# Last attention tile reordered, unread products in waits, experts read ahead: one fused adapter, attention and expert layer

**Trace summary.** How to read it: one execution, slowest core, us unless ns; L and a number is a source line. 1 busy time by engine, 2 the same in 40 slices (tenths; PEclk the granted TensorE clock), 3 DMA queues, 4 the chain that set the end, 5 groups by cost and what they waited for, 6 DMA issues and landing times.

```text
span 536.0 us, 8766 instructions
## 1 busy us (share of the span) xinstructions
PE 482.9 (90%) x2845; PEld 411.1 (77%) x2845; DVE 335.6 (63%) x656; ACT 189.6 (35%) x413; POOL 261.9 (49%) x280
## 2 busy tenths in 40 slices
PE   6999999998899999999999999777599999999950
PEld 3888888886886989898897979774378887888730
DVE  3433232246688989999989898966488543444416
ACT  1322232214333333333333334432177544444320
POOL 2676701115596444443646455555235554555550
PEclk9899999999699999999999999988799999999985
DMA  8987799999721020101030305877666655666559
GB/s 283 312 277 240 256 280 340 339 340 354 212 79 42 0 51 1 39 1 42 2 83 0 83 2 150 328 230 255 222 169 104 101 101 92 101 103 100 89 78 296
DMA packets 67391, 82.78 MB, mean 154 GB/s; under 512 B 20993, under 2 KB 57346, under 8 KB 67330
## 3 DMA queue, kind: packets, MB, share of 16 engines
q1 hardware_dynamic: 56306, 61.16, 38.0%
q0 software_dynamic: 11040, 21.04, 17.7%
HBM read 45.54 MB, written 33.50 MB: 147 GB/s over the span
## 4 chain that ended last, share of the span: by engine, by line
PE 64%; DVE 14%; DMA 7%; issue 7%; POOL 3%; ACT 2%; SPq 1%; ACTq 0%; POOLq 0%; DVEq 0%
PE ringA L1331 21%; PE ringT L1331 14%; PE wide L1331 13%; PE wide L1734 5%; DVE z L1067 3%; PE ringT L1439 3%; DMA moe_acc<-y,xs 2%; DVE oT_lo L1047 2%; PE wide L1454 2%; DMA seq_ids<-in_seq_adapter 2%; PE wide L1707 2%; DMA xs<-moe_rows 1%; DVE qs L985 1%; PE ringA L1726 1%; DVE qc L985 1%
## 5 line engine op out<-in xcount | busy, mean ns | idle before, releaser
L682 POOL DMA_INDIRECT moe_acc<-y,xs x47 | 72.7, 1546 | 68.7 <-ACT y L693 62.7
L549 POOL TENSOR_TENSOR qr<-qc,qs 128x256 f32<-128x256 f32 x80 | 56.9, 736 | 35.6 <-DVE qs L985 34.9
L1331 PE MATMUL ringT<-ew,xsT_hi 128*128 (+1 forms) x188 | 62.5, 413 | 0.5 <-DVE xsT_lo L1258 0.5
L1734 PE MATMUL wide<-ew,mactT 128*128 (+1 forms) x188 | 48.8, 382 | 1.5 <-DVE mactT L1263 1.5
L1268 DVE TENSOR_TENSOR mact<-msilu,ringT 128x256 f32<-128x256 f32 x47 | 19.7, 419 | 46.6 <-ACT msilu L876 43.8
L1331 PE MATMUL ringA<-qkvw_hi,hT_hi 128*128 128x512 f32 x96 | 41.5, 432 | 5.5 <-DVE qs L985 4.8
L592 POOL DMA_INDIRECT moe_rows<-hx,slot x32 | 33.9, 1059 | 19.7 <-DVE hx L1143 8.8
L1331 PE MATMUL ringA<-qkvw_hi,hT_lo 128*128 128x512 f32 x96 | 38.4, 400 | 0.0
L1331 PE MATMUL ringA<-qkvw_lo,hT_hi 128*128 128x512 f32 x96 | 38.4, 400 | 0.0
L693 ACT ACTIVATE y<-wide,xs 128x256 f32<-128x256 f32 x47 | 22.3, 474 | 42.7 <-PE wide L1734 33.8
L1331 PE MATMUL ringT<-ew,xsT_lo 128*128 (+1 forms) x94 | 37.2, 396 | 0.0
(11 more groups left out here) (254 smaller groups left out, 1364.5 us busy)
## 6 DMA issues: line engine op xcount, KB each, us to landing
moe_rows<-fill SPq DMA_DIRECT2D x8, 2208.0 KB, 19.8
ew_raw<-in_expert_w SPq DMA_DIRECT2D x16, 512.0 KB, 5.6
xs<-moe_rows SPq DMA_DIRECT2D x47, 138.0 KB
staging<-in_cond_w SPq DMA_DIRECT2D x8, 576.0 KB, 4.1
cw_hi<-in_cond_w POOLq DMA_DIRECT2D x8, 576.0 KB, 5.6
v_blk<-v SPq DMA_DIRECT2D x32, 128.0 KB
ew<-in_expert_w SPq DMA_DIRECT2D x16, 256.0 KB, 5.3
qkvw_hi<-in_qkv_w POOLq DMA_DIRECT2D x6, 512.0 KB, 5.7
```

The lines of the kernel that those rows point to most:

```text
L549: last = pool.tensor_tensor(rot[:, :, f, :], cos[:, :, f, :], sin[:, :, 1 - f, :], ALU.add)
L682: pool.indirect_dma_start(out=acc_dram[b % NACC], out_offset=bass.IndirectOffsetOnAxis(xs[:, b % XSR, TOKEN:TOKEN + 1].bitcast(I32), 0), i ...
L1331: mm = pe.matmul(out, a, b, start=first and i == 0, stop=last and i == 2, skip_group_check=True)
L1734: mm = pe.matmul(down_bank[b % 2], mactT[:, k * P:(k + 1) * P], w, start=k == 0, stop=k == KD - 1)
```

**Starting point.**

- runs, us: 529.81, 532.47, 536.69
- profiled execution, us: 537.78, its span 536.0
- granted TensorE clock, mean: 0.959
- PE busy: 482.9 us (90%)
- DVE busy: 335.6 us (63%)
- POOL busy: 261.9 us (49%)
- ACT busy: 189.6 us (35%)
- chain that ended last, shares of the span by engine: PE 64%, DVE 14%, DMA 7%, issue 7%, POOL 3%, ACT 2%

**Task.**

```python
# a feed-forward layer with one of 8 low-rank adapters for each sequence
h = silu(lora(x, Wg, Ag, Bg)) * lora(x, Wu, Au, Bu)
c = lora(h, Wd, Ad, Bd)
# attention: 32 heads on 8 key heads of 64, inside each sequence of 32
hn = rms(c) * ln_w
q, k = rope(hn @ wq, hn @ wk); v = hn @ wv
x1 = c + softmax(causal(q @ k.T / 8)) @ v @ wo
# 16 experts, 4 for each token
h2 = rms(x1) * ff_ln_w
topv, topi = top_k(h2 @ wg, 4)
weights = scatter(topi, softmax(topv))
moe = sum_e weights[e] * ((silu(h2 @ w1[e]) * (h2 @ w3[e])) @ w2[e])
out = x + x1 + moe
```

**Modification.** It has four parts.

*Tile 0's turns.* Behind `turn_qk(0, 2)` and `turn_qk(0, 3)` TensorE makes one unread product each, into banks 0 and 1 of `wide`. The wait that the banks' earlier readers are done is moved ahead of the loop.

*The last tile.* VectorE: norms 0 and 1, then place, slots and gates of tile 5, the residual of tile 6, norms 2 and 3, then low parts 0 and 1, the low part of tile 6's rows, low parts 2 and 3; tile 6's rows and gates before its place and slots. TensorE: turns 0 and 1, one unread product, a wait for all norms, tile 6's rows, turns 2 and 3, output part 0, tile 6's logits, output parts 1 to 3, tile 6's ranks, output parts 4 to 7. ScalarE follows that order. GpSimd makes tile 7's row scale behind the third scatter of tile 6, not the second. One unread product is added ahead of tile 7's logits and one ahead of its ranks.

*Ahead of the loop.* Five and two unread products become 2, 2, 3, 2 and 2, with waits between them: for tile 7's gates, for the landing of tile 6's scatters, for the expert table, for the landing of tile 7's.

*The loop.* ScalarE loads the expert of the next block right behind y, ahead of the silu, and no longer behind its wait for the down product.

```diff
 GpSimd
             for k in range(TOPK):
                 scatter(t - 1, k)
-                if k == 1:
+                if k == 2:
                     moe_rows(t)
...
 ScalarE
             gates_exp(t - 2)
-            for a in range(KVP):
-                outputs_hi(t, a)
-            residual_square(t - 1)
+            outputs_hi(t, 0)
+            outputs_hi(t, 1)
             act_e.wait_ge(kl_full, NT + 3)
             kl_hi(t - 1, None)
+            outputs_hi(t, 2)
+            outputs_hi(t, 3)
+            residual_square(t - 1)
             expert_hi(2)
             gates_exp(t - 1)
-            residual_square(t)
             act_e.wait_ge(kl_full, NT + 4)
             kl_hi(t, None)
+            residual_square(t)
             gates_exp(t)
...
+            def expert_of(b):
+
+                return ORDER[b] if b < NE else act_e.value_load(blk_exp[0:1, b - NE:b - NE + 1], min_val=0, max_val=NE - 1)
+
-            def scaled(b):
+            def scaled(b, e):
...
-                    e = act_e.value_load(blk_exp[0:1, b - NE:b - NE + 1], min_val=0, max_val=NE - 1)
                     g = xs[:, b % XSR, bass.ds(e + WT, 1)]
...
+            of_next = expert_of(0)
...
                 if b >= 3:
-                    if b - 3 == NE:
+                    scaled(b - 3, of_next)
+                    if b - 2 == NE:
                         act_e.wait_ge(tab_done, 2)
-                    scaled(b - 3)
+                    if b - 2 < NBLK:
+                        of_next = expert_of(b - 2)
...
 VectorE
             hits(t - 2)
-            norm(t, range(KVP))
-            outputs_low(t, 0)
+            norm(t, range(2))
             place(t - 2)
             slots(t - 2)
             gates(t - 2)
+            residual(t - 1)
+            norm(t, range(2, KVP))
+            outputs_low(t, 0)
             outputs_low(t, 1)
-            residual(t - 1)
+            rows_low(t - 1, None)
             outputs_low(t, 2)
             outputs_low(t, 3)
-            rows_low(t - 1, None)
             read_logits(t - 1)
             hits(t - 1)
-            residual(t)
+            last_moe_rows(t - 1)
+            gates(t - 1)
             place(t - 1)
             slots(t - 1)
-            last_moe_rows(t - 1)
-            gates(t - 1)
+            residual(t)
             rows_low(t, None)
...
 TensorE, tile 0
+            pe.wait_ge(meansq1_done, NT)
             for c in range(2, QKC):
                 turn_qk(0, c)
+                if c < QKC - 1:
+                    unread_products(1, wide[:, c - 2, :])
...
 TensorE, last tile
-            for a in range(KVP):
-                turn_o(t, a)
+            turn_o(t, 0)
+            turn_o(t, 1)
+            unread_products(1, wide[:, 0, :])
+            pe.wait_ge(o_normed, KVP * NT)
+            rows_turned(t - 1, None)
+            turn_o(t, 2)
+            turn_o(t, 3)
             for part in range(OPARTS):
                 attention_out(t, part, False)
-                if part == 1:
-                    rows_turned(t - 1, None)
-                if part == 4:
+                if part == 0:
                     bank_read(t - 1, t - 1)
                     logits(t - 1)
-            bank_read(t, t - 1)
-            ranks(t - 1)
+                if part == 3:
+                    bank_read(t, t - 1)
+                    ranks(t - 1)
             rows_turned(t, None)
+            unread_products(1, gu_bank[1])
             bank_read(t, t)
             logits(t)
+            unread_products(1, gu_bank[1])
             bank_read(t + 1, t)
             ranks(t)
...
 TensorE, ahead of the loop
-                    if b == NE:
-                        pe.wait_ge(tab_done, 2)
...
-            keep_clock(5)
+            unread_products(2, gu_bank[1])
+            pe.wait_ge(gates_done, NT)
+            unread_products(2, gu_bank[1])
+            pe.wait_ge(hx_out[(t - 1) % HXR], 16 * TOPK * NT // HXR)
+            unread_products(3, gu_bank[1])
+            pe.wait_ge(tab_done, 2)
+            unread_products(2, gu_bank[1])
             pe.wait_ge(hx_out[t % HXR], 16 * TOPK * NT // HXR)
-            keep_clock(2)
+            unread_products(2, gu_bank[1])
             pe.wait_ge(ends_done, 1)
             rows_in_turned(0)
```

More of the change, by code:

```diff
@@ L883, in scaled @@
                 if b < NE:
-                    g = xs[:, b % XSR, WT + ORDER[b]:WT + ORDER[b] + 1]
+                    g = xs[:, b % XSR, WT + e:WT + e + 1]
                 else:
-                    e = act_e.value_load(blk_exp[0:1, b - NE:b - NE + 1], min_val=0, max_val=NE - 1)
                     g = xs[:, b % XSR, bass.ds(e + WT, 1)]
@@ L1525, in first_clock, with unread_products @@
                     pe.matmul(wide[:, 0, :], act[:, 0, 0:P], act[:, 0, :], start=True, stop=True, skip_group_check=True)
+            def unread_products(n, bank):
+                for _ in range(n):
+                    pe.matmul(bank, ident[:, :], resid[:, 0:2, :].rearrange("p t d -> p (t d)"), start=True, stop=True,
+                              skip_group_check=True)
             pe.wait_ge(act_zero, 1)
@@ L1586, in ranks @@
                           ).then_inc(rank_full, 1)
-            def unread_products(n, bank=0):
-                for _ in range(n):
-                    pe.matmul(ringA[:, bank, :], ident[:, :], resid[:, 0:2, :].rearrange("p t d -> p (t d)"), start=True, stop=True,
-                              skip_group_check=True)
             def attend(t, before=True, moe=True, rows=True):
@@ L1628, in attend @@
                     pe.wait_ge(qk_read, QKC * 2)
-                    unread_products(1)
+                    unread_products(1, ringA[:, 0, :])
                     turn_qk(t + 1, 3)
-                    unread_products(1)
+                    unread_products(1, ringA[:, 0, :])
                     turn_qk(t + 1, 4)
-                    unread_products(1)
+                    unread_products(1, ringA[:, 0, :])
                 if rows or moe:
@@ L1645, in attend @@
                         pe.wait_ge(v_lo_done, NT)
-                        unread_products(1, 1)
+                        unread_products(1, ringA[:, 1, :])
                     logits(t - 2)
@@ L1743, in expert_of @@
                 if b not in of_block:
-                    if b == NE:
-                        pe.wait_ge(tab_done, 2)
                     of_block[b] = pe.value_load(blk_exp[0:1, b - NE:b - NE + 1], min_val=0, max_val=NE - 1)
                 return of_block[b]
-            def keep_clock(n):
-                for _ in range(n):
-                    pe.matmul(gu_bank[1], ident[:, :], resid[:, 0:2, :].rearrange("p t d -> p (t d)"), start=True, stop=True,
-                              skip_group_check=True)
-            keep_clock(5)
+            unread_products(2, gu_bank[1])
[5 more added lines that the diff above has]
+            unread_products(2, gu_bank[1])
             pe.wait_ge(hx_out[t % HXR], 16 * TOPK * NT // HXR)
-            keep_clock(2)
+            unread_products(2, gu_bank[1])
             pe.wait_ge(ends_done, 1)
```

**Estimate beforehand.** TensorE was taken to bound the kernel except at the first attention turns, last tile and expert loop. Terms 3.5 + 2.4 + 1.4 + 1.2 + 0.6 = 9.1 us, less half of A: 7.35 off 532.47 gives 525.1, range 518 to 530.

**After the run.** Run time went down by 1.4%.

Six runs of the changed kernel took 524.73 to 527.33 us, median 526.39; six of the kernel before, beside them, 529.81 to 536.69, median 533.59. The ratio is 0.986, interval 0.982 to 0.991: faster by 1.4%, 7.2 us. That is inside the 2% that the forecast called the same, but clear of no change: the interval is 0.9% wide, so a measurement tells more here than the forecast took it to. The forecast was 525.1 in a range of 518 to 530, and 7.35 us off a median of 532.47. With the runs that came with the experiments there are 69 more of before (mean 533.8, standard error 0.4, from 528.1 to 542.2) and 12 of after in all (mean 526.2, standard error 0.3, from 524.7 to 527.6). The gain in the mean is 7.7 ± 0.5, and the standard deviation of the runs fell from 3.2 us to 1.0.

What follows compares the result with a forecast made beforehand.

Steps and rivals of the forecast that it cites:

- C: Ahead of the expert loop: unread products spread over waits, the two behind the landing at full clock; gain 1.4 us.
- B: Last tile: the new order brings tile 6's scatters and the last landing forward; gain 2.4 us, bounds 1.2 and 3.9.
- D: Expert loop: loading the next expert ahead makes y and scatters earlier; 1.2 us in the loop, 0.6 behind it.
- A: Tile 0's first turns: two unread products in the gaps keep the clock full; 3.5 us, half in the median.
- the bound of 4.8: Tile 0: upper limit in us if scores and three projections all ran at full clock, without waiting for VectorE.
- The hold-up of TensorE at the output turns: Last tile: eight transposes took 2.10 us, held up 0.8 or more; its return would cost up to 1.2.
- a sign of failure that the forecast named: Last tile and loop head: the forecast fails if earlier scatters and expert loads slow each other's landing; no size given.
- The cover I named: Expert loop: the early load was to stand between y and silu, where ScalarE has 1.13 us free.
- rival 4: Expert loop: the read ahead delays silu in 31 blocks, making the kernel slower, 544.6 us with 1.7 us; chance 0.06.
- The scatter's long row: GpSimd's last scatter: 1.93 us against 0.97 beside VectorE's split; 0.96 returns if they meet again, else 0.96 better.
- The second: Rival for the whole kernel: all gains come and the clock losses are in every run; 520.8 us, chance 0.26.
- The third: Rival for the whole kernel: clock gains absent, leaving 1.2 of B and 1.8 of D; 529.5 us, chance 0.20.

Runs made afterwards that it cites:

- E11: Changed kernel with the last tile in the old order and without its three unread products; twelve runs, mean 528.7 ± 0.2 us.
- E2: Kernel before plus only the two unread products behind tile 0's turns; twelve runs, mean 531.9 ± 0.7 us, ratio 0.996.
- E6: Changed kernel without the two unread products in tile 0's turns; six runs, mean 527.4 ± 1.1 us.
- E3: Kernel before plus only the new order of the last tile with its three unread products; mean 532.4 ± 0.7 us, ratio 0.998.
- E1: Kernel before, unchanged, profiled and timed again; twelve runs, mean 533.1 ± 0.6 us.
- E5: Kernel before plus only ScalarE's read ahead of experts in the loop; twelve runs, mean 531.0 ± 0.7 us, ratio 0.997.
- E10: Changed kernel without the three unread products in the last tile's own work, order kept; six runs, mean 527.5 ± 0.8 us.
- E12: Changed kernel with the old five and two unread products ahead of the expert loop; six runs, mean 526.4 ± 0.4 us.
- E4: Kernel before plus only the new spread of unread products ahead of the expert loop; mean 533.7 ± 1.0 us, ratio 1.002.
- E9: Changed kernel with VectorE's split of the third expert's weights moved ahead of tile 7's residual; six runs, mean 525.8 ± 0.3 us.
- E7: Changed kernel again, no edit; six runs, mean 526.1 ± 0.5 us.

**Why the prediction was right, step by step.**

**The sum.** 9.1 us of the profiled execution were forecast, and 11.26 came (span 536.04 to 524.78): tile 0 3.67, middle 1.03, last tile 3.69, head -0.19, loop 1.96, tail 1.30, less 0.20 by which tile 0's scores start later. Of the median 7.35 were forecast and 7.2 came. The difference between the two is the point on which the forecast turned: that the profiled execution lost more than a median run. Without that step it would have been 523.4. That 7.35 and 7.2 lie so close is in part luck, because the terms miss in both directions: C's 1.4 are worth 0.2 ± 0.5, B's 2.4 are 1.3 ± 0.8 by themselves, D's 1.8 came as 2.4 ± 1.1. The four parts measured alone add to 5.8 ± 2.2, all together give 7.7 ± 0.5; what B and C give only together (E11) can be part of the difference.

**A, right, with its doubt.** Forecast 3.5 in a run that has the dip, half of it in the median. The dip costs 3.3 to 3.7 (27.93 to 28.25 against 24.6), four of six profiles of the old tile 0 meet it (the half was a choice, with no count behind it), and the time of the part is 1.9 ± 0.9 alone (E2) and 1.3 ± 1.2 in the changed kernel (E6). The Trainium skill, "TensorE: Matmul & The Clock Gate", section "What's actually happening", says that the point at which the clock changes varies from run to run of the same kernel; E3 and E6, with the same 0.66 busy us ahead of scores and clocks of 1.00 and 0.57 behind, agree. The products cost nothing in the gap, as forecast. Of the bound of 4.8 the stage gives 3.67, because behind the first half of the scores VectorE's masks set the pace (138.9 to 142.4 us in after's chain), as the forecast had it.

**B, right in its path; that its size fits is luck.** The last norm was to end 1.2 later, and ends 6.85 behind the sum of the weights instead of 5.6: right. Tile 6's first scatter was to come 4.8 earlier, and in the first two profiles comes 6.2 earlier (14.02 against 20.24), 3.5 earlier than in profiles of the old order without a dip (17.55). Tile 7's gates end 3.2 earlier instead of 1.9, so GpSimd waits between the tiles, as it should. The hold-up of TensorE at the output turns did not come back: eight transposes take 1.23 in after's chain. The landing was to come 2.4 earlier. Against the first profile it comes 3.7 earlier, against E1 and E5 2.6, and only 1.0 where the clock was full under the old order: most of B's gain in the first pair is a loss of the clock in tile 7's outputs that the forecast did not price apart, and that not every run has. The time measured for B in the changed kernel is 2.6 ± 0.4 (E11), near the 2.4, but of this 1.0 is the landing and the rest the part of C that leans on it, which I had not seen. Alone it gives 1.3 ± 0.8 (E3).

**C, mis-sized.** Forecast 1.4, its step "the two behind the landing take 2.04 at full clock instead of 3.78". In the profiled execution it gave nothing (3.81): not two products stood behind the landing but most of seven, held back by the wait for tile 6's rows, and partly at half clock. In five other profiles (E6 to E10) the head takes 2.34 to 2.40, as forecast, but E12 puts the part's worth in time at 0.2 ± 0.5. What I did not see is that a product behind a wait is no longer spread over free time: it starts when the wait ends, and tile 6's rows land only about 4 us before tile 7's. Part of that is a sign of failure that the forecast named, scatters that meet the loads of expert weights: tile 6's last scatter took 7.37 us to land, and 6.0 to 7.5 in all profiles with the new order, against 5.6 to 6.4 in E1, E4, E5 and E11. SyncE issues expert weights from 358.5 to 362.4 there; that they are the cause is not shown.

**D, right in its mechanism, priced low in the loop.** Forecast 1.2 in the loop and 0.6 behind it; E5 gives 2.4 ± 1.1 in all, which the forecast's 1.8 does not contradict. In the loop it is 2.1 (132.9, the mean of five profiles without it, against 130.8, the mean of the nine with it), and 3.1 between E1 and E5, which met the same dips. Of the 2.1, 1.4 are TensorE's products' waits for rows, 0.8 to 2.9 in the profiles without it, of which the first shows 1.6, and 0 to 0.7 with it; where the other 0.7 lies was not traced. One row was read short: a later load with its register steps was taken as 0.56, and y stood 0.67 or more behind its product. Behind the last product the last scatter starts 0.78 earlier, where 0.6 was forecast. The cover I named was wrong: the load runs under y itself, not in silu's free time, which is 1.03 behind the loads where it was 0.49 (1.13 ahead of the first load in both kernels). That removes rival 4, whose 1.7 us would have had to come in the stretch between y and silu.

**The scatter's long row.** I had said that 0.96 us return if it meets VectorE's split again. The Trainium skill, "SBUF — State Buffer", section "Who interferes with whom", says that the two lock each other out, and E9 agrees for the length of GpSimd's row (1.74 to 0.97, and 0.99 to 1.18 for the new neighbour). But the row's length had no part in the landing (3.77 and 3.89 behind the start of the scatter), so there was nothing to return.

**Rivals.** The second (520.8) took the dips as there in every run; the profiles of E3 and E4 and the runs of E6 rule that out. The third (529.5) took the dip in the prologue as absent, which holds for two profiles of six, and left 3.0 us for B and D; it is 3.1 us above the median, and B with what C leans on it (2.6) and D (2.4) gave more than it had.

**What to carry to other kernels.**

Where the slow clock comes and goes, one profile is a draw: count the dip over several profiles and over the clocks of all runs before pricing its removal, and take from the profiled loss the share of runs that have it. Where two profiles met the same dips, as E1 and E5 did, their difference is the change alone. Read the price of a stretch from a row inside it: the free time ahead of the first load said nothing of that behind it. An unread product behind a wait belongs to that wait: count how many stand between the end of the wait and the work that follows, and set their length at full and at half clock against the gap. A row that shrinks on an engine is no gain until the thing that waits for it, here the landing, moves as well.

**What the hardware showed.**

- With the same instructions and the same idle time ahead of it, 12 us of tile 0 ran at a clock of 1.00 in E3 and 0.57 in E6. The runs of the kernel before follow their mean clock: 3.8 to 5.4 us for 0.01, by the set of runs.
- A dip need not cost anything: those from 363 to 367 us in E7, under unread products, and from 360 to 367 in E10 left the last tile at 30.0 us.
- GpSimd's row of an indirect transfer can be long (1.74 or 1.93 us instead of 0.97) without the transfer landing later: 3.4 to 4.1 us behind the start of the row in all profiles, and 3.4 where the row was 1.93.
- A register load on ScalarE issued right behind an activation ran beside it (it starts at 425.1, with the y of 425.07, and takes 0.48; y takes 0.47).
